# Attention stage of a transformer layer: TensorE transposes and one weight buffer in place of transposing DMAs and five weight buffers

## The diff under test

The two transposing DMAs of the attention (Vtm<-Vfm once per head, PTs<-Pst once per block) become transposes on TensorE in groups of up to four 128x128 tiles, each group followed by a VectorE copy out of PSUM. PTs is one buffer where there were two. The head's weights come in one DMA into one buffer, which is loaded again when the whole projection of a head has been done. The memset of half of Vfm goes.

```diff
-            wsl = [p2.enter_context(nc.sbuf_tensor(f"wsl{i}", [128, 4096], BF16))
-                   for i in range(5)]
+            PTs = p2.enter_context(nc.sbuf_tensor("PTs", [128, 2048], BF16))
+            wbig = p2.enter_context(nc.sbuf_tensor("wbig", [128, 16896], BF16))
...
-            sch.emit("vector", lambda e: e.memset(Vfm[64:128, :], 0.0),
-                     waits=list(entry2), inc="sV")
...
-                wdone = {}
-                for g in range(5):
-                    g0, gw = GROUPS[g]
-                    w = ([("sT", g_consumed.get((h - 1, g), 0))]
-                         if h > 0 else list(entry2))
-                    src = wkqv[h].rearrange("(c p) e -> p c e", p=128)[:, :, g0:g0 + gw]
-                    dst = wsl[g][:, 0:8 * gw].rearrange("p (c e) -> p c e", c=8)
-                    sch.emit("gpsimd", lambda e, d=dst, s=src: e.dma_start(d, s),
-                             waits=w + [("sW", sch.cnt["sW"])], inc="sW",
-                             inc_amt=16)
-                    wdone[g] = sch.cnt["sW"]
+                w = ([("sT", g_consumed.get(h - 1, 0))] if h > 0 else list(entry2))
+                sch.emit("gpsimd", lambda e, h=h: e.dma_start(
+                    wbig[:].rearrange("p (c e) -> p c e", c=8),
+                    wkqv[h].rearrange("(c p) e -> p c e", p=128)),
+                    waits=w + [("sW", sch.cnt["sW"])], inc="sW", inc_amt=16)
+                whead_done = sch.cnt["sW"]
...
-                        if jj == max(1, gw // 128) - 1:
-                            g_consumed[(h, g)] = sch.cnt["sT"]
+                        if g == 4:
+                            g_consumed[h] = sch.cnt["sT"]
...
-                sch.emit("sync", lambda e: e.dma_start_transpose(
-                    Vtm[:].rearrange("p (i q) -> p i q", i=16),
-                    Vfm[:].rearrange("p (i k) -> p i k", i=16)),
-                    waits=[("sV", vfm_done), ("sT", av_done.get((h - 1, 15), 0)),
-                           ("sIO", sch.cnt["sIO"])],
-                    inc="sIO", inc_amt=16)
-                vt_io_prev[0] = sch.cnt["sIO"]
+                for vg in range(4):
+                    tiles = [
+                        (lambda e, col, i2=4 * vg + q: e.transpose(
+                            psT[:, col: col + 128],
+                            Vfm[:, 128 * i2: 128 * (i2 + 1)], ident[:]))
+                        for q in range(4)]
+                    psT_group(tiles,
+                              lambda e, col, vg=vg: e.tensor_copy(
+                                  Vtm[:, 256 * vg: 256 * (vg + 1)].rearrange(
+                                      "p (s v) -> p s v", s=4),
+                                  psT[:, col: col + 512].rearrange(
+                                      "p (s v) -> p s v", s=4)[:, :, 0:64]),
+                              waits_extra=[("sV", vfm_done),
+                                           ("sT", av_done.get((h - 1, 15), 0))])
+                vtm_done = sch.cnt["sV"]
...
-                    PTs = PTs2[par]
-                    sch.emit("sync", lambda e, par=par, ntile=ntile, PTs=PTs: e.dma_start_transpose(
-                        PTs[:, 0: 128 * ntile].rearrange("p (i q) -> p i q", i=ntile),
-                        Pst[par][:, 0: 128 * ntile].rearrange("p (i k) -> p i k", i=ntile)),
-                        waits=[("sV", nrm),
-                               ("sT", av_done.get((h, qb - 2),
-                                      av_done.get((h - 1, 15), 0))),
-                               ("sIO", sch.cnt["sIO"])],
-                        inc="sIO", inc_amt=16)
-                    pt_io = sch.cnt["sIO"]
-                    tr_done[(h, qb)] = pt_io
+                    for tg in range((ntile + 3) // 4):
+                        cnt4 = min(4, ntile - 4 * tg)
+                        tiles = [
+                            (lambda e, col, i2=4 * tg + q, par=par: e.transpose(
+                                psT[:, col: col + 128],
+                                Pst[par][:, 128 * i2: 128 * (i2 + 1)], ident[:]))
+                            for q in range(cnt4)]
+                        psT_group(tiles,
+                                  lambda e, col, tg=tg, cnt4=cnt4: e.tensor_copy(
+                                      PTs[:, 512 * tg: 512 * tg + 128 * cnt4],
+                                      psT[:, col: col + 128 * cnt4]),
+                                  waits_extra=[("sV", nrm),
+                                               ("sT", av_done.get(
+                                                   (h, qb - 1),
+                                                   av_done.get((h - 1, 15), 0)))])
+                    tr_done[(h, qb)] = sch.cnt["sT"]
+                    ptv = sch.cnt["sV"]
```

More of the change, by code:

```diff
@@ L594, in build_program @@
             Vfm = p2.enter_context(nc.sbuf_tensor("Vfm", [128, 2048], BF16))
-            Vtm = p2.enter_context(nc.sbuf_tensor("Vtm", [128, 2048], BF16))
+            Vtm = p2.enter_context(nc.sbuf_tensor("Vtm", [128, 1024], BF16))
             Pst = [p2.enter_context(nc.sbuf_tensor(f"Pst{i}", [128, 2048], BF16))
                    for i in range(2)]
-            PTs2 = [p2.enter_context(nc.sbuf_tensor(f"PTs{i}", [128, 2048], BF16))
-                    for i in range(2)]
-            wsl = [p2.enter_context(nc.sbuf_tensor(f"wsl{i}", [128, 4096], BF16))
-                   for i in range(5)]
+            PTs = p2.enter_context(nc.sbuf_tensor("PTs", [128, 2048], BF16))
+            wbig = p2.enter_context(nc.sbuf_tensor("wbig", [128, 16896], BF16))
             entry2 = [("sT", m1["sT"]), ("sV", m1["sV"]), ("sS", m1["sS"]),
@@ L608, in build_program @@
             bankV = {b: m1["sV"] for b in range(6)}
-            sch.emit("vector", lambda e: e.memset(Vfm[64:128, :], 0.0),
-                     waits=list(entry2), inc="sV")
             g_consumed = {}
-            vt_io_prev = [0]
             exp_piece = {}
@@ L637, in build_program @@
                         for ts in range(4):
-                            w = [("sW", wdone[g]),
+                            w = [("sW", whead_done),
                                  ("sS", bankS[ts]), ("sV", bankV[ts])]
@@ L647, in build_program @@
                                 sch.emit("tensor",
-                                         lambda e, g=g, gw=gw, c=c, jj=jj, ofw=ofw,
+                                         lambda e, g0=g0, c=c, jj=jj, ofw=ofw,
                                          outap=outap, ts=ts: e.matmul(
                                              outap,
-                                             wsl[g][:, gw * c + 128 * jj:
-                                                    gw * c + 128 * jj + ofw],
+                                             wbig[:, 2112 * c + g0 + 128 * jj:
+                                                  2112 * c + g0 + 128 * jj + ofw],
                                              ln2_fm[:, 2048 * c + 512 * ts:
@@ L687, in build_program @@
                                              bkqv_sb[0:64, 17 * h + 16: 17 * h + 17]),
-                                         waits=[("sT", mmj), ("sV", v_init),
-                                                ("sIO", vt_io_prev[0])],
+                                         waits=[("sT", mmj), ("sV", v_init)],
                                          inc="sV")
@@ L758, in build_program @@
                                  waits=[("sV", mxd),
-                                        ("sIO", tr_done.get((h, qb - 2), 0))],
+                                        ("sT", tr_done.get((h, qb - 2), 0))],
                                  inc="sS")
@@ L794, in build_program @@
                         if i2 == 0:
-                            w = [("sIO", pt_io),
+                            w = [("sV", max(ptv, vtm_done)),
                                  ("sS", bankS[ob]), ("sV", bankV[ob])]
                         sch.emit("tensor",
-                                 lambda e, i2=i2, ob=ob, ntile=ntile, PTs=PTs: e.matmul(
+                                 lambda e, i2=i2, ob=ob, ntile=ntile: e.matmul(
                                      psF[0:64, 512 * ob: 512 * ob + 128],
-                                     Vtm[:, 128 * i2: 128 * i2 + 64],
+                                     Vtm[:, 64 * i2: 64 * (i2 + 1)],
                                      PTs[:, 128 * i2: 128 * (i2 + 1)],
```

## The computation

```python
def _L0_attn_ref(x, Wkqv, bkqv, Wp, bp):
    Bm, Nm, Dm = x.shape                                   # 8, 2048, 1024
    y = jnp.einsum('bnd,hde->bhne', x, Wkqv) + bkqv[None, :, None, :]
    k = y[..., :Dm]
    q = y[..., Dm:2 * Dm]
    v = y[..., 2 * Dm:]                                    # width 64
    A = jnp.einsum('bhnd,bhmd->bhnm', q, k) / jnp.sqrt(jnp.float32(Dm))
    mask = jnp.tril(jnp.ones((Nm, Nm), dtype=bool))
    A = jnp.where(mask[None, None], A, -jnp.inf)
    A = jax.nn.softmax(A, axis=-1)
    sa = jnp.einsum('bhnm,bhmd->bnhd', A, v).reshape(Bm, Nm, Dm)
    return sa @ Wp + bp

x = x + 0.5 * ffn(layernorm(x))
x = x + _L0_attn_ref(layernorm(x), Wkqv, bkqv, Wp, bp)
x = x + 0.5 * ffn(layernorm(x))
```

## Where the time went without the edit

| | value |
|---|---|
| time, median of 2 runs | 9145.77 us (8924.28 to 9367.25) |
| profiled execution, time | 8843.75 us |
| profiled execution, span | 8841.9 us |
| TensorE busy | 5023.8 us (57%) |
| VectorE busy | 1653.4 us (19%) |
| ScalarE busy | 1239.5 us (14%) |
| the chain that ended last, by engine | PE 55%, DMA 20%, DVE 12%, ACT 6%, issue 6% |
| of it, DMA PTs<-Pst | 9% |
| of it, DMA Vtm<-Vfm | 1% |

### Profiler output for the unedited kernel

The page is one execution under the profiler, slowest core; times in us unless marked ns, Lnnn a source line. Parts: engine busy times, 40 slices in busy tenths (PEclk is TensorE's granted clock), DMA queues, the critical chain, the costliest instruction groups (busy, mean ns, idle before and its releaser), DMA issues.

```text
span 8841.9 us, 62348 instructions; the slowest of 8 cores (8816.9 to 8841.9 us)
## 1 busy us (share of the span) xinstructions
PE 5023.8 (57%) x21760; PEld 2253.8 (25%) x21760; DVE 1653.4 (19%) x3339; ACT 1239.5 (14%) x2572; POOL 175.5 (2%) x231
## 2 busy tenths in 40 slices
PE   4465466475574655747566474664747554446555
PEld 1122222232232322313223132332323222112222
DVE  2202202122121221212212111121212211210210
ACT  1102101111111111111111111111111111101110
POOL 0000000000000000000000000000000000000000
PEclk9677777687786877868778687886868777767777
DMA  3221223111120111111111110111111002322122
GB/s 73 48 31 38 46 31 53 19 28 25 25 32 18 29 21 27 30 19 30 21 27 27 24 29 18 29 24 25 31 19 28 15 14 85 80 50 31 38 46 41
DMA packets 490403, 293.19 MB, mean 33 GB/s; under 512 B 340816, under 2 KB 474224, under 8 KB 487792
## 3 DMA queue, kind: packets, MB, share of 16 engines
q0 software_dynamic: 154192, 155.24, 12.0%
q1 hardware_dynamic: 335904, 133.97, 6.5%
HBM read 339.49 MB, written 25.17 MB: 41 GB/s over the span
## 4 chain that ended last, share of the span: by engine, by line
PE 55%; DMA 20%; DVE 12%; ACT 6%; issue 6%; DVEq 1%; ACTq 0%; SPq 0%; POOLq 0%
PE psF L649 22%; PE psF L722 15%; DMA PTs<-Pst 9%; PE psF L415 8%; ACT Pst L753 5%; PE psF L379 5%; DVE stat L740 4%; DMA f2b<-f 3%; PE psF L798 3%; DMA f2a<-f 3%; DVE Pst L774 1%; PE psF L336 1%; DMA Vtm<-Vfm 1%; DMA f1b<-f 1%; DVE psF L734 1%
## 5 line engine op out<-in xcount | busy, mean ns | idle before, releaser
L649 PE MATMUL psF<-ln_fm,wsl 128*128 128x512 bf16 x8704 | 1905.0, 382 | 44.6 <-DMA wsl<-wkqv 44.6
L798 PE MATMUL psF<-PTs,Vtm 128*64 128x128 bf16 x2176 | 277.8, 310 | 2454.3 <-DMA PTs<-Pst 2454.3
L722 PE MATMUL psF<-Kb,Qb 128*128 128x512 bf16 (+3 forms) x5120 | 1351.0, 436 | 17.1 <-DVE Vfm L684 17.1
L649 PEld LDWEIGHTS psF<-ln_fm,wsl 128*128 128x128 bf16 x8704 | 860.7, 99 | 1084.0 <-issue 82.7
L798 PEld LDWEIGHTS psF<-PTs,Vtm 128*64 128x64 bf16 x2176 | 224.6, 168 | 2565.2 <-issue 2565.2
L722 PEld LDWEIGHTS psF<-Kb,Qb 128*128 128x128 bf16 x5120 | 566.0, 118 | 732.1 <-issue 465.8
L753 ACT ACTIVATE Pst<-psF,stat 128x512 bf16<-128x512 f32 (+3 forms) x640 | 399.0, 623 | 2086.9 <-DVE stat L744 2050.8
L672 ACT ACTIVATE Qb<-psF,bkqvq_sb 128x512 bf16<-128x512 f32 x512 | 352.0, 688 | 1386.0 <-PE psF L649 1385.9
L734 DVE TENSOR_TENSOR psF<-psF,mneg 128x128 f32<-128x128 f32 x256 | 76.7, 300 | 2501.1 <-PE psF L722 2501.1
L415 PE MATMUL psF<-mhb,f2b 128*128 128x512 bf16 x1024 | 352.3, 522 | 326.8 <-DMA f2b<-f 318.9
L415 PE MATMUL psF<-mha,f2a 128*128 128x512 bf16 x1024 | 351.4, 521 | 324.0 <-DMA f2a<-f 316.1
(11 more groups left out here) (101 smaller groups left out, 2046.4 us busy)
## 6 DMA issues: line engine op xcount, KB each, us to landing
wsl<-wkqv POOLq DMA_DIRECT2D x64, 1024.0 KB, 8.5
f2a<-f POOLq DMA_DIRECT2D x64, 512.0 KB, 5.3
f2b<-f POOLq DMA_DIRECT2D x64, 512.0 KB, 5.3
f1a<-f POOLq DMA_DIRECT2D x8, 1024.0 KB, 9.8
xta<-x SPq DMA_DIRECT2D x4, 2048.0 KB, 7.8
xs<-xta SPq DMA_DIRECT2D x4, 2048.0 KB, 7.9
x1t<-xs SPq DMA_DIRECT2D x4, 2048.0 KB, 8.6
xs<-x1t SPq DMA_DIRECT2D x4, 2048.0 KB, 7.3
```

Of the source, the lines that this page charges most:

```text
L649: outap=outap, ts=ts: e.matmul(outap, wsl[g][:, gw * c + 128 * jj: gw * c + 128 * jj + ofw], ln2_fm[:, 2048 * c + 512 * ts: 2048 * c + 512 ...
L722: lambda e, c=c, i=i, kw=kw, st=st, qb=qb: e.matmul(bank(st[i], kw), Qb[:, 2048 * c + 128 * qb: 2048 * c + 128 * (qb + 1)], Kb[:, 2048 * c ...
L798: lambda e, i2=i2, ob=ob, ntile=ntile, PTs=PTs: e.matmul(psF[0:64, 512 * ob: 512 * ob + 128], Vtm[:, 128 * i2: 128 * i2 + 64], PTs[:, 128 ...
```

## Measured

New time over old: 0.9616, so faster.

The changed kernel takes 0.9616 of the time of the kernel before, with a 95% interval of 0.9543 to 0.9689. The profiled execution's span goes from 8,841.9 to 8,542.5 us, 299 us less. The median of all runs is 8,770.56 us against 9,024.15 us of the kernel before; both medians contain executions in which one die ran at a lower clock, and the ratio leaves those out.

The account below looks back on a forecast made before the run. One serial chain binds the attention blocks, with TensorE waiting for P's transposing transfer. From 8,842 us, 280 for the transposes and 100 for the clock come off, giving 8,460, a little more unprofiled: 8,500 us predicted, range 8,330 to 8,790.

Parts of the forecast that it names:

- the 380 that the sum took off: Whole kernel: 280 us from swapping transfers for transposes in 16 heads plus 100 us from faster scores, off 8,842 us.
- The clock's part of the sum: Attention scores: transposes start TensorE 1 to 3 us sooner, more columns run at 2.4 GHz; 0.4 us a block, 100 us.
- Up to 55 us a head of transfers out, 36 us of transposes in, 17 to 18 us a head left.: Attention blocks: P's transfers removed, one to four groups of transposes and copies added per block; 280 us less in 16 heads.
- 4.33 + 0.27 - 3.2: A head's last block: P's transfer of 4.33 us and 0.27 us before TensorE starts go, four groups costing 3.2 us come.
- V's groups on TensorE cost about 1 us and the first block's gain.: First block of a head: V's 4.4 us transfer hid the softmax, its four groups don't; about 1 us and that block's gain lost.
- The whole weight load stays hidden.: Next head's one weight transfer starts when the projection ends; the blocks leave it about 250 us, so nothing waits.
- The rival of the forecast: Weight transfer not hidden: each head waits 40 us, 640 in all, less the 280: about 9,200 us; any slowdown given 0.03.

## Review

### Why the prediction was right, and where one term of it failed

The time and the direction were forecast (8,500 us, with a sum of 8,460 for the profiled execution, which took 8,542.5 us): 299 us came of the 380 that the sum took off. **The main cause is the one named: P's transposing DMAs in the chain gave way to TensorE transposes with VectorE copies.** With the transposes alone, and the five weight loads kept, the kernel took 8,556.2 us, 286 of the 299 us. The clock's part of the sum, 100 us, didn't come at all; the time lies in the range of 8,330 to 8,790 us without it.

- *Up to 55 us a head of transfers out, 36 us of transposes in, 17 to 18 us a head left.* The difference is right: 18.7 us a head by the two traces, 299 us against the forecast 280. The last block gained 1.2 us, forecast 4.33 + 0.27 - 3.2 = 1.4: its transposes and copies took 3.54 us and not 3.2, and the way with the DMA 4.75 us and not 4.6.
- *V's groups on TensorE cost about 1 us and the first block's gain.* This was wrong in sign and small: the way from the end of V's projection to the first product with V went from 7.0 to 6.1 us, a gain of 0.9 us a head. The forecast let V's transfer of 4.4 us hide the first block's softmax, and gave no gain for P's first transfer of 2.23 us, which was chained behind it and is gone too.
- *An earlier start of TensorE gives the scores 100 us of faster clock.* This is the term that failed; it measured nothing. The scores of 15 blocks are busy 83.5 us before and 83.6 us after, and those of the whole kernel 1,351.0 and 1,357.7 us.

Where the clock went is best seen in steps of one microsecond after the product with V of one block begins, in the kernel before (window, us, busy of PE, PEld, DVE, ACT and POOL, PEclk, DMA share, GB/s) and then in the changed one:

```profile
4360.16:4361.16 1.00, 1.00 (x10) 1.00 (x11) 0.00 (x0) 0.00 (x0) 0.00 (x0) 0.50 0.00 0
...
4362.16:4363.16 1.00, 1.00 (x4) 0.40 (x3) 0.00 (x0) 0.20 (x1) 0.00 (x0) 0.62 0.00 0
4363.16:4364.16 1.00, 1.00 (x7) 0.45 (x5) 0.00 (x0) 0.00 (x0) 0.00 (x0) 1.00 0.00 0
```

```profile
4567.41:4568.41 1.00, 0.07 (x1) 0.03 (x1) 0.61 (x2) 0.00 (x0) 0.00 (x0) 0.50 0.00 0
4568.41:4569.41 1.00, 1.00 (x10) 1.00 (x11) 0.00 (x0) 0.00 (x0) 0.00 (x0) 0.50 0.00 0
...
4570.41:4571.41 1.00, 1.00 (x4) 0.40 (x3) 0.00 (x0) 0.21 (x1) 0.00 (x0) 0.60 0.00 0
4571.41:4572.41 1.00, 1.00 (x7) 0.41 (x5) 0.00 (x0) 0.00 (x0) 0.00 (x0) 1.00 0.00 0
```

In this block the granted clock goes in both kernels from 0.50 (1.2 GHz) to 1.00 (2.4 GHz) 2.8 us after the product begins. The changed kernel had TensorE at work 3.3 us earlier, with the transposes, and the rise came no sooner. Other blocks differ, so the mean counts. Over blocks 5 to 15 of all heads, by the clock records of the two traces, the full clock came 4.4 us after the product began in the kernel before (2.7 to 6.2 us) and 4.5 us after it in the changed kernel (2.8 to 6.2 us). The trace of the changed kernel also has stretches in which TensorE does nothing but transposes. The first two rows are after a pause, at the end of the first feed-forward stage; the last three are after matmuls at the full clock, in the output projection:

```profile
1355.00:1356.50 1.50, 1.23 (x10) 0.84 (x11) 1.01 (x3) 0.00 (x0) 0.00 (x0) 0.50 0.00 0
1356.50:1358.00 1.50, 1.29 (x12) 0.87 (x10) 1.02 (x3) 0.00 (x0) 0.00 (x0) 0.50 0.00 0
...
7120.00:7121.50 1.50, 0.61 (x8) 0.46 (x8) 0.62 (x1) 0.07 (x1) 0.00 (x0) 1.00 0.00 0
...
7123.00:7124.50 1.50, 0.77 (x8) 0.48 (x8) 1.29 (x3) 0.00 (x0) 0.00 (x0) 0.96 0.00 0
7124.50:7126.00 1.50, 0.91 (x8) 0.70 (x9) 1.28 (x3) 0.00 (x0) 0.00 (x0) 0.50 0.00 0
```

Transposes didn't bring the clock up in the first stretch, which is 5.1 us long and so proves little by itself, as some blocks had to wait up to 6.2 us; in the second it fell while they ran, with TensorE busy for about half of the time. The Trainium skill, TensorE: Matmul & The Clock Gate, PE-mode transpose, says that the full clock doesn't engage for transposes; by that the term is nought. The two means and the first stretch agree with it. In the second stretch transposes did run at the full clock, for 4 us, before it fell.

Ordinary matmuls do count. With eight of them between the last transposes and the product the kernel took 8,421.1 us, 121 us less, 106 us of it in the scores. The full clock came 3.3 us after the product began (mean of the same blocks), which is 4.4 us after the first of the eight: counted from the first ordinary matmul the delay is that of the other two kernels, as if the transposes ahead weren't there. With some 40 to 130 ordinary matmuls in each softmax pause the fastest run took 8,235.14 us, and four cores compared one with one took some 310 us less (8,193.8 to 8,210.8 us for 8,504.9 to 8,524.0), with a granted clock of 0.75 to 1.00 in the blocks. Whether transposes don't count for their kind or for the waits between their groups wasn't told apart by a run of its own.

- *The whole weight load stays hidden.* Right for this kernel, and for a reason the forecast didn't give. The projection never waited for it after the first head. But with the weight load in one piece and the old transposing DMAs the kernel took 9,181.6 us, 340 us more than before, because the load is issued half a microsecond ahead of V's transfer, the DMA engines take a packet of each in turn (4.2 KB of the load, 256 B of V's), and V's lands after 26.8 us in place of 4.4. The rival of the forecast (40 us a head, 9,200 us) had nearly that time by another mechanism. The change escapes it only because V too went to TensorE: with V alone put back on the DMA the kernel took 8,833.7 us, and with the load then made to wait for V's transfer 8,506.9 us.

So the two halves of the change don't add: the weight half costs 340 us alone and gains 14 us at most beside the transposes, 9 of them in the first head.

### What to carry to other kernels

When a change takes small transposing DMAs out of a chain, the gain is the transfer less the groups of transposes and copies; price both from rows of the same trace, and give nothing for the clock unless the added TensorE work is ordinary matmuls, which here brought 121 and some 310 us where transposes brought none. A large load that no one waits for can still be felt through a small transfer on the chain that is issued beside or behind it; look at what is in flight when the small one is issued, and let the load wait for it. Test the halves of a change apart before keeping both: one of them may live on the other.

### What the runs showed of the hardware that was not expected

- A transposing DMA of 512 KB issued on another queue half a microsecond after a load of 4,224 KB landed after 26.8 us, about when the load did (26.5 us), and in 4.3 us when the load was issued behind it. The Trainium skill, DMA: Bandwidth & Descriptors, Issuing engines are not separate DMA queues, says that transfers issued by different engines run on the same DMA engines and interleave. The trace agrees: in 20 us with both in flight the engines moved 905 packets of the load and 895 of the transposing DMA. An equal share of packets was 94% of the bytes for the load, whose packets were 16 times as large.
- Transposes at the full clock took 216 to 219 ns each, and yet the granted clock fell from 1.00 to 0.50 during 32 of them, in groups of four, which kept TensorE busy for about half of the time, and stayed at 0.50 through 32 transposes after a pause that kept it busy for over 80% of 5.1 us.
- 21,760 matmuls of no use in the pauses of the softmax made the kernel some 310 us faster: the scores of 15 blocks went from 83.6 to 69.5 us busy.
